# Expert layers of a four-layer transformer: every token through every expert, or only the chosen pairs

## The chip, the cores and the metric

The kernel runs on one NeuronCore of a Trainium2 chip. The metric is the device time of one execution in microseconds (us), the median over several runs. A time in a profile row comes from one profiled execution, counted from its span's start.

## The reference, cut to what matters

The network keeps `x` (2048 tokens of 128 features) through four layers, each an attention part and a feed-forward part. Three feed-forward parts choose among experts; the sizes stand in the comments.

```python
# L1_ffn: 7 experts of 352 hidden, top 2, and one expert that all tokens share
probs = softmax(x @ wr.T + rb); scores, idx = top_k(probs, 2)
scores = scores / scores.sum(-1, keepdims=True)
out = expert(x, sg, su, sd)
for e in range(7): out += w[..., e:e + 1] * expert(x, rg[e], ru[e], rd[e])   # w: scores, 0 where not chosen
# expert(h, g, u, d) = (silu(h @ g.T) * (h @ u.T)) @ d.T
# L2_ffn: the same with 8 experts of 256 hidden, top 2, and a shared one
# L3_ffn: 4 experts of 512 hidden, the best one with weight 1, no shared one
```

## The kernel before, in words

The program is a chain of phases. A phase opens a block for each engine, the engines meet by semaphores, and a barrier of all engines ends it (line 333). Activations live in SBUF: `x` as 16 tiles of 128 tokens, `hT` the normalized tokens turned with features on partitions, `fw` the weights of one feed-forward part, `xw` those of one attention part. All arithmetic of the expert layers is fp32.

`prepare` (lines 367 to 490) normalizes `x` into `xn` and turns it into `hT`. `moe_phase` is the expert layer. A unit is one piece of at most 128 hidden features of one expert for one group of 512 tokens: TensorE multiplies the gate and the up weights (stationary) with 512 columns of `hT` (lines 1158 and 1159), ScalarE takes silu out of PSUM (1196), VectorE multiplies the two (1224), and TensorE contracts the product with the down weights, four times 128 tokens (1168). After the last piece of an expert, VectorE adds its result to `x`, scaled per token by a router weight that is zero where the expert wasn't chosen (1241). TensorE expands unit k+1 before it contracts unit k. L1 has 4 groups of 8 experts of 3 pieces, 96 units; L2 4 of 9 of 2, 72; L3 4 of 4 of 4, 64.

`Routing` makes the router weights inside the same phase: 16 small matmuls (1021), then ranking by comparing all pairs of experts of a token on VectorE (1035 to 1066), spread in five parts between the first units. In L1 and L2 `NextNorm` normalizes for the next attention part inside the last group of units. The weights of the next attention part are fetched by SyncE at the start of the phase (448).

Of the kernel before, what the change touches and what calls it, by code (L numbers as in the profile page):

```python
# [14 lines left out]
P = 128  # L15
# [17 lines left out]
L3F_EXPERTS, L3F_HID = 4, 512  # L33
WARM = 4
# [5 lines left out]
def pieces(n):  # L40
# [20 lines left out]
    "L1f": [("gate", 8 * L1F_HID), ("up", 8 * L1F_HID), ("down", 8 * 3 * C), ("router", L1F_EXPERTS),  # L61
            ("rb_row", L1F_EXPERTS)],
    "L2f": [("gate", 9 * L2F_HID), ("up", 9 * L2F_HID), ("down", 9 * 2 * C), ("router", L2F_EXPERTS)],
    "L3f": [("wv2", L3F_EXPERTS * 2 * L3F_HID), ("down", L3F_EXPERTS * 4 * C), ("wq", C), ("wqr", C), ("wk", C),
# [3 lines left out]
CW = [("ident", P), ("before", 64)]  # L68
# [39 lines left out]
class Memory:  # L108


    def __init__(self, nc, ctx):
# [32 lines left out]
        self.identb = sb("identb", [P, P], BF16)  # L144
        self.onesb = sb("onesb", [P, P], BF16)
        self.key_mask = sb("key_mask", [P, B * SK], BF16)

    def hold_wide(self, nc, ctx, tag):
# [32 lines left out]
        self.pO = ps("pO", [P, 2, 2, P])  # L181
        self.pG = ps("pG", [P, 512])
# [235 lines left out]
def load_phase(nc, m, x, ctxT, wx, const):  # L418

    with Phase(nc, "load") as ph:  # L420
# [10 lines left out]
        @ph.block.vector  # L431
        def _(dve):
            dve.memset(m.onesb[:, :], 1.0)
            dve.memset(m.ones[:, :], 1.0)
            dve.memset(m.key_mask[:, :], 0.0)
            dve.wait_ge(loaded, 64)
            dve.tensor_copy(m.identb[:, :], m.k["ident"])


def fetch_sync(ph, fetch):  # L440

    if fetch is None:
# [560 lines left out]
class Routing:  # L1003

    PARTS = 5

    def __init__(self, ph, m, router, experts, keep, bias=None, softmax=True, eps=None):
        self.router, self.E, self.keep, self.bias, self.softmax, self.eps = router, experts, keep, bias, softmax, eps
        self.scored, self.shifted, self.exped = (ph.sem(n) for n in ("router_scored", "router_shifted", "router_exped"))
        self.steps = ph.sem("router_steps")  # L1010
        E = experts
        self.p, self.weight = m.scores16[:, :, 0:E], m.weight[:, :, 0:E]
        self.logits = m.pG[:, 0:TILES * E].rearrange("p (t e) -> p t e", e=E)
        flat = wide(m.o)
        self.more, self.same = (flat[:, n * 1024:n * 1024 + TILES * E * E].rearrange("p (t e f) -> p t e f", e=E, f=E)
                                for n in range(2))

    def pe(self, pe, m):
        E = self.E
        for t in range(TILES):  # L1020
            last = pe.matmul(m.pG[:, t * E:(t + 1) * E], m.hT[:, t * P:(t + 1) * P], self.router, start=True, stop=True)  # L1021
        last.then_inc(self.scored, 1)

    def act(self, act):
        if self.softmax:
            act.wait_ge(self.shifted, 1)
            act.activation(self.p, self.p, ACT.Exp).then_inc(self.exped, 1)

    def dve(self, dve, m, st, part):
        E, p, wt, rank = self.E, self.p, self.weight, m.rank[:, :, 0:self.E]  # L1030
        other = p.unsqueeze(2).broadcast_to([P, TILES, E, E])
        if part == 0:
            dve.wait_ge(self.scored, 1)
            if self.bias is None:
                st.done(dve.tensor_copy(p, self.logits))
            else:
                st.done(dve.tensor_tensor(p, self.logits, row(self.bias, TILES), ALU.add))
            if self.softmax:
                st.done(dve.tensor_reduce(m.sum[:, :], p, AX_X, ALU.max))
                dve.tensor_tensor(p, p, each(m.sum[:, :], E), ALU.subtract).then_inc(self.shifted, 1)  # L1040
        if part == 1:
            if self.softmax:
                dve.wait_ge(self.exped, 1)
                st.done(dve.tensor_reduce(m.var[:, :], p, AX_X, ALU.add))
                st.done(dve.reciprocal(m.rstd[:, :], m.var[:, :]))
                st.done(dve.tensor_tensor(p, p, each(m.rstd[:, :], E), ALU.mult))
            st.done(dve.tensor_tensor(self.more, other, each(p, E), ALU.is_gt))
        if part == 2:
            before = m.k["before"].rearrange("p (e f) -> p e f", f=8)[:, 0:E, 0:E].unsqueeze(1).broadcast_to(
                [P, TILES, E, E])  # L1050
            st.done(dve.tensor_tensor(self.same, other, each(p, E), ALU.is_equal))
            st.done(dve.tensor_tensor(self.same, self.same, before, ALU.mult))
        if part == 3:
            st.done(dve.tensor_tensor(self.more, self.more, self.same, ALU.add))
            st.done(dve.tensor_reduce(rank, self.more, AX_X, ALU.add))
        if part == 4:
            if not self.softmax:
# [1800 lines left out]
```

## Time before and how to read the profile before

| what | value |
|---|---|
| median of 3 runs | 2914.54 us |
| lowest and highest run | 2911.52 and 2919.23 us |
| span of the profiled execution | 2918.0 us |
| its own time beside the span | not listed apart |
| TensorE busy | 2365.1 us, 81% of the span |
| VectorE, ScalarE, GpSimd busy | 1608.4, 1263.6, 921.0 us |
| DMA, mean over the span | 19 GB/s |

PE is TensorE's matmuls, PEld its weight loads (they overlap), DVE VectorE, ACT ScalarE, POOL GpSimd, SP SyncE; a q behind a name is that engine's queue. L1168 is line 1168. An fp32 matmul stands as two matmul records, and the records of neighbours overlap, so cadences are read from starts. A row of idle time names what ended it behind an arrow.

### The profile page before, as it was taken

Reading aid. Unit: us, or ns where it says so; the run is one execution under the profiler, and the core shown is the slowest. Engines: PE = TensorE matmul, PEld = TensorE weight load, DVE = VectorE, ACT = ScalarE, POOL = GpSimd, SP = SyncE. Lnnn points to the kernel's source line nnn. Section 1 sums busy time; section 2 is a strip of 40 time slices with the busy share of each in tenths; the row PEclk is TensorE's granted clock in tenths of the full one; section 3 lists DMA queues with packets and bytes.
Section 4 is the critical chain, followed back from the end, with each engine's and each line's share of the span. In section 5 each row is a group of like instructions: output and inputs, shape, how many; then the busy total and the mean of one; then the engine's idle time right before and its main releaser. Section 6 shows DMA issues by size and latency. Waiting matters only on the chain. (4 is left out here: it accounts for less than half of the span.)

```text
span 2918.0 us, 43741 instructions
## 1 busy us (share of the span) xinstructions
PE 2365.1 (81%) x15615; PEld 1451.1 (50%) x15616; DVE 1608.4 (55%) x3761; ACT 1263.6 (43%) x2872; POOL 921.0 (32%) x907
## 2 busy tenths in 40 slices
PE   3973677767765887999669799789999998399798
PEld 1432355435631223666447666456666665255565
DVE  5766664476456775434555454545555554666433
ACT  1652465346623675222124322256666665135221
POOL 2312773177302330000000000057767776054000
PEclk9986899889976998999879799989999999689799
DMA  5620000000005230000010000010000000042000
GB/s 140 79 24 6 1 1 1 0 1 1 1 1 113 41 48 1 15 1 1 1 49 1 7 24 1 8 56 1 1 1 1 1 1 1 11 48 33 1 1 15
DMA packets 49828, 54.05 MB, mean 19 GB/s; under 512 B 9264, under 2 KB 47920, under 8 KB 48720
## 3 DMA queue, kind: packets, MB, share of 16 engines
q1 hardware_dynamic: 42992, 41.68, 8.3%
q0 software_dynamic: 4896, 8.81, 0.9%
q8 instruction: 127, 2.08, 0.3%
q10 hardware_dynamic: 1728, 0.79, 0.2%
q14 instruction: 85, 0.70, 0.1%
HBM read 24.25 MB, written 1.05 MB: 9 GB/s over the span
## 5 line engine op out<-in xcount | busy, mean ns | idle before, releaser
L2067 POOL TENSOR_SCALAR L3x_prob<-L3x_prob,L3x_inverse 128x512 f32<-128x512 f32 x256 | 395.5, 1562 | 182.6 <-DVE L3x_inverse L2245 182.6
L1224 DVE TENSOR_TENSOR W_probT<-W_prob,W_pS 128x512 f32<-128x512 f32 (+1 forms) x232 | 159.3, 687 | 341.7 <-ACT W_prob L1196 339.6
L1196 ACT ACTIVATE W_prob<-W_pS 128x512 f32<-128x512 f32 (+1 forms) x232 | 138.4, 596 | 463.1 <-PE W_pS L1159 463.0
L1168 PEld LDWEIGHTS W_pT<-fw,W_probT 128*128 128x128 f32 (+1 forms) x1856 | 242.9, 191 | 115.9 <-issue 105.1
L1168 PE MATMUL W_pT<-fw,W_probT 128*128 128x128 f32 (+1 forms) x1856 | 245.5, 275 | 3.1 <-DVE W_probT L1224 3.1
L2207 DVE CUSTOM_DVE_ANT_0 L3x_prob<-L3x_pS,L3x_mask_now 128x512 f32<-128x512 f32 x256 | 166.0, 686 | 147.4 <-PE L3x_pS L2075 147.4
L1158 PE MATMUL W_pS<-hT,fw 128*128 128x512 f32 (+1 forms) x464 | 240.8, 601 | 0.0
L1159 PE MATMUL W_pS<-hT,fw 128*128 128x512 f32 (+1 forms) x464 | 239.3, 597 | 0.0
L2152 ACT ACTIVATE L3x_prob<-L3x_prob,L3x_row_top 128x512 f32<-128x512 f32 x256 | 183.2, 716 | 73.0 <-DVE L3x_row_top L2207 73.0
L871 DVE TENSOR_REDUCE L1x_row_top<-L1x_pS 128x2 f32<-128x1024 f32 x128 | 155.2, 1223 | 63.0 <-PE L1x_pS L686 62.4
L815 ACT ACTIVATE L1x_prob_by_key<-L1x_pX 128x512 f32<-128x512 f32 x256 | 146.2, 597 | 91.0 <-PE L1x_pX L693 87.5
L2088 PE MATMUL L3x_pT<-const,L3x_prob 128*128 128x128 f32 x1024 | 137.0, 277 | 10.3 <-POOL L3x_prob L2067 10.3
L1159 PEld LDWEIGHTS W_pS<-hT,fw 128*128 128x128 f32 (+1 forms) x464 | 87.2, 188 | 114.6 <-issue 114.6
L2062 POOL CAST L3x_mask_now<-key_mask 128x512 f32<-128x512 bf16 x8 | 4.9, 613 | 403.1 <-POOLq L333 403.1
L2075 PE MATMUL L3x_pS<-L3x_kT,L3x_qT 64*128 64x512 f32 x512 | 129.0, 623 | 0.0
L1591 ACT ACTIVATE L0f_prob<-L0f_prob,L0f_row_top 128x128 f32<-128x128 f32 (+1 forms) x256 | 106.5, 422 | 50.9 <-DVE L0f_row_top L1650 50.8
L2088 PEld LDWEIGHTS L3x_pT<-const,L3x_prob 128*128 128x128 f32 x1024 | 115.6, 142 | 24.8 <-POOL L3x_prob L2067 14.7
L2144 PE MATMUL L3x_pO<-L3x_probT,L3x_v 128*64 128x256 f32 x1024 | 126.8, 390 | 0.7 <-ACT L3x_o_turned L2193 0.7
L1840 POOL MEMSET L2x_o_pair<- 128x256 f32 x1 | 0.3, 316 | 366.8 <-POOLq L333 366.8
L1517 PE MATMUL L0f_pG<-fw,hT 128*128 128x512 f32 x128 | 78.8, 747 | 41.7 <-DVE L0f_qT L1697 19.2
L693 PE MATMUL L1x_pX<-L1x_query_stack,L1x_key_stack 53*128 53x256 bf16 x512 | 99.3, 288 | 15.9 <-DMA L1x_key_stack<-key_mask 11.8
L2214 DVE COPY L3x_probT<-L3x_pT 128x512 f32<-128x512 f32 x128 | 88.5, 691 | 39.1 <-PE L3x_pT L2088 39.0
(380 smaller groups left out, 5056.5 us busy)
## 6 DMA issues: line engine op xcount, KB each, us to landing
L0x_key_stack<-xw SPq DMA_DIRECT2D x48, 128.0 KB
L1x_key_stack<-xw SPq DMA_DIRECT2D x96, 64.0 KB
L3f_stacks<-L3f_qk_part SPq DMA_DIRECT2D x96, 64.0 KB
fw<-in_f_L3f SPq DMA_DIRECT2D x1, 4483.5 KB, 14.1
fw<-in_f_L1f POOLq DMA_DIRECT2D x1, 4359.0 KB, 15.2
fw<-in_f_L0f POOLq DMA_DIRECT2D x1, 3890.0 KB, 14.7
fw<-in_f_L2f SPq DMA_DIRECT2D x1, 3460.0 KB, 12.0
L0x_query_stack<-xw SPq DMA_DIRECT2D x42, 64.0 KB
```

Source lines behind the costliest of these rows:

```text
L815: act.activation(m.prob[:, n % 8, 2 * half:2 * half + 2, :], m.pX[:, half, :].rearrange("p (c n) -> p c n", n=S), ACT.Exp).then_inc(a.expe ...
L871: dve.tensor_reduce(m.top[:, g % 3, at:at + 2], m.pS[:, j % 2, :].rearrange("p (t k) -> p t k", k=SK), AX_X, ALU.max, negate=True).then_in ...
L1158: pe.matmul(prod[0:size, k % 2, :], gate(n % PIECES), moving, start=True, stop=True)
L1159: pe.matmul(prod[0:size, 2 + k % 2, :], up(n % PIECES), moving, start=True, stop=True).then_inc(expanded, 1)
L1168: last = pe.matmul(m.pT[:, order % 2, t * C:(t + 1) * C], hidden[0:size, k % 2, t * P:(t + 1) * P], down(i), start=i == 0 and t == 0, stop ...
L1196: act.activation(gated[0:size, k % 2, 0:GROUP], prod[0:size, k % 2, :], func, bias=bias).then_inc(activated, 1)
L1224: ins = dve.tensor_tensor(out, gate, up, ALU.mult)
L2067: pool.tensor_scalar(prob(u, h, t), prob(u, h, t), m.inverse[:, u % 2, h, t:t + 1], None, ALU.mult).then_inc(a.normed, 1)
L2075: last = pe.matmul(m.pS[:, 2 * t + h, :], m.qT[at:at + WIDE, u % 3, t * P:(t + 1) * P], m.kT[at:at + WIDE, u % 3, :], start=True, stop=True)
L2088: last = pe.transpose(m.pT[:, half, (c * QT + t) * P:(c * QT + t + 1) * P], prob(u, h, t)[:, at:at + P], m.k["ident"])
L2152: act.activation(prob(u, h, t), prob(u, h, t), ACT.Exp, scale=-1.0, bias=m.top[:, u % 2, h, t:t + 1], accum_out=m.total[:, u % 2, h, t:t + ...
L2207: dve.tensor_tensor_reduce(prob(u, h, t), m.pS[:, 2 * t + h, :], m.mask_now[:, b % 2, :], -1.0, 3.0e38, ALU.add, ALU.min, accum_out=m.top[ ...
```

## The change

The three expert layers no longer pass every token through every expert. A new class `Dispatch` ranks the experts and gives each chosen pair of token and expert a slot: pairs are grouped by expert, and each expert's group is padded to whole tiles of 128 rows. `most_tiles` fixes how many tiles there are whatever the router says: 38 in L1, 39 in L2, 19 in L3. GpSimd scatters the rows (128 features, a row number, a share) into a table `sent` in HBM with indirect DMAs of 128 rows each, 32, 32 and 16 of them. SyncE loads the table tile by tile into a ring of 8. For each tile TensorE turns the rows, multiplies them (stationary) with the expert's gate and up weights (moving), turns the hidden rows back, and multiplies with the down weights. The weights' place in `fw` is in a register that TensorE loads from a table for each tile (`value_load`). VectorE scales the result by the share, GpSimd scatters it home into `answer` in HBM with one indirect DMA a tile, and at the end SyncE loads `answer` back and VectorE adds it to `x`. The shared expert of L1 and L2 keeps the old form (12 and 8 units) while the rows are sent.

`Routing`, `NextNorm` and the expert weights inside `moe_phase` go. L1 and L2 get a `prepare` phase behind the expert layer for the norm that `NextNorm` did. The constants grow from 192 to 416 columns, and the tables are filled with blank rows (12,288 in all, by three DMAs of SyncE from HBM to HBM) during the second attention phase of L0's feed-forward part.

```diff
+def most_tiles(experts, keep):
+    return (keep * TOK + experts * (P - 1)) // P
...
+class Dispatch:
...
+    def count_pe(self, pe, m):
+        pe.wait_ge(self.enrolled, 1)
+        pe.matmul(m.pO[:, 0:(TILES + 1) * E], m.aboveb[:, :], m.member[:, :, :].rearrange("p t e -> p (t e)"), ...)
+        for t in range(TILES):
+            last = pe.matmul(m.pO[...], m.onesb[:, :], m.member[:, t:t + 1, :].broadcast_to([P, n, E]), ...)
+        last.then_inc(self.counted, 1)
...
+    def place_dve(self, dve, m, st):
+        dve.wait_ge(self.counted, 1)
...
+        dve.tensor_copy(m.slot[:, :, :], m.share[:, :, :]).then_inc(self.placed, 1)
...
+def routed_phase(nc, m, name, mail, w, src, hidden, ...):
...
+        def _(sp):
+            if fetch is not None:
+                sp.dma_start(*fetch).then_inc(fetched, 16)
+            sp.wait_ge(sent, 16 * K * TILES)
+            for j in range(J):
+                if j >= RING:
+                    sp.wait_ge(left[j % RING], 16 * (j // RING))
+                sp.dma_start(m.arrived[:, j % RING, :], mail.sent[j * P:(j + 1) * P, :]).then_inc(arrived[j % RING], 16)
+            for n in range(RING):
+                sp.wait_ge(left[n], 16 * ((J - n + RING - 1) // RING))
+            for g in range(GROUPS):
+                for k in range(K):
+                    sp.dma_start(m.back[:, k, g * GT:(g + 1) * GT, :], mail.answer[at:at + GROUP, :]...)
...
+        def _(pool):
+            pool.wait_ge(copied, K)
+            pool.wait_ge(route.placed, 1)
+            for k in range(K):
+                for t in range(TILES):
+                    pool.indirect_dma_start(out=mail.sent[:, :], out_offset=...m.slot[:, k, t:t + 1]...,
+                        in_=m.staged[:, k, t, :], in_offset=None).then_inc(sent, 16)
+            for j in range(J):
+                pool.wait_ge(answered, j + 1)
+                pool.indirect_dma_start(out=mail.answer[:, :], ...
+                    in_=m.leaving[:, j % RING, :], in_offset=None).then_inc(left[j % RING], 16)
...
+            def turn(j):
+                pe.wait_ge(arrived[j % RING], 16 * (j // RING + 1))
+                if j >= 1:
+                    pe.wait_ge(taken, j)
+                pe.transpose(m.pO[:, 0:P], m.arrived[:, j % RING, 0:C], m.k["ident"]).then_inc(turned, 1)
...
+            def shrink(j, r):
+                pe.wait_ge(hidden_taken, j + 1)
+                if j >= 1:
+                    pe.wait_ge(answered, j)
+                for i in range(N):
+                    last = pe.matmul(m.pG[:, 0:C], m.hidT[:, j % 2, i * P:(i + 1) * P],
+                                     weights(r, 2 * hidden + i * C, C), start=i == 0, stop=i == N - 1)
...
+            route.score_pe(pe, m)
+            route.count_pe(pe, m)
+            for u in range(U):
+                expand(u)
+                if u > 0:
+                    contract(u - 1)
...
+            pe.wait_ge(route.listed, 1)
+            for j in range(-1, J + 2):
+                if j + 1 < J:
+                    turn(j + 1)
+                    owner[j + 1] = pe.value_load(m.table[0:1, j + 1:j + 2], min_val=0, max_val=(E - 1) * stride)
+                if 0 <= j < J:
+                    grow(j, owner[j])
+                if 0 <= j - 1 < J:
+                    flip(j - 1)
+                if 0 <= j - 2:
+                    shrink(j - 2, owner.pop(j - 2))
...
+        def _(act):
+            for k in range(K):
+                act.activation(m.staged[:, k, :, 0:C], src[:, :, :], ACT.Copy).then_inc(copied, 1)
+            route.exp_act(act)
...
+            for j in range(J + 1):
+                if j < J:
+                    act.activation(m.fired[:, j % 2, 0:hidden], gate_bank(j), ACT.Silu).then_inc(fired, 1)
+                if j >= 1:
+                    act.activation(m.hidT[:, (j - 1) % 2, 0:N * P], m.pT[:, (j - 1) % 2, 0:N * P], ACT.Copy)...
...
+        def _(dve):
+            route.rank_dve(dve, m, st)
+            if softmax:
+                route.share_dve(dve, m, st)
+            route.place_dve(dve, m, st)
+            route.list_dve(dve, m, st, J)
...
+            for j in range(-1, J + 2):
+                if j + 1 < J:
+                    take(j + 1)
+                if 0 <= j < J:
+                    cross(j)
+                if 0 <= j - 2:
+                    answer(j - 2)
+            for g in range(GROUPS):
+                dve.wait_ge(returned[g], 16 * K)
+                for k in range(K):
+                    ins = dve.tensor_tensor(here, here, wide(m.back[:, k, g * GT:(g + 1) * GT, :]), ALU.add)
```

## Rows read from the trace of the kernel before

**Rows 1.** Windows of the three expert stages: start and end, length, busy time by engine, clock, DMA.

```profile
1167.66:1434.80 267.14, 260.72 (x1200) 163.79 (x1200) 114.76 (x278) 67.46 (x112) 0.00 (x0) 0.98 0.02 5
1675.00:1883.05 208.05, 200.32 (x912) 128.34 (x912) 104.11 (x271) 53.28 (x88) 0.00 (x0) 0.97 0.03 11
2734.87:2911.80 176.93, 174.47 (x800) 111.82 (x800) 65.16 (x136) 39.49 (x65) 0.00 (x0) 0.98 0.00 1
```

**Rows 2.** Groups of instructions, whole span: busy, mean ns, idle before and what ended it.

```profile
L1224 DVE TENSOR_TENSOR W_probT<-W_prob,W_pS 128x512 f32<-128x512 f32 (+1 forms) x232 | 159.3, 687 | 341.7 <-ACT W_prob L1196 339.6 <-issue 1.8
L1196 ACT ACTIVATE W_prob<-W_pS 128x512 f32<-128x512 f32 (+1 forms) x232 | 138.4, 596 | 463.1 <-PE W_pS L1159 463.0
```

**Rows 3.** Timeline of TensorE in L1's steady state: start, length, records.

```profile
1414.92 1.05 PE L1168 MATMUL W_pT<-fw,W_probT 128*128 128x128 f32 x8
...
1415.81 1.02 PE L1158 MATMUL W_pS<-hT,fw 128*96 128x512 f32 x2
...
1416.67 1.02 PE L1159 MATMUL W_pS<-hT,fw 128*96 128x512 f32 x2
...
1417.53 1.05 PE L1168 MATMUL W_pT<-fw,W_probT 128*128 128x128 f32 x8
```

**Rows 4.** Timeline of weight loads: eight fp32 transposes of 128x128 in L3's attention.

```profile
2106.94 0.86 PEld L2088 LDWEIGHTS L3x_pT<-const,L3x_prob 128*128 128x128 f32 x8
```

**Rows 5.** Timeline of L1's router: scores on TensorE, then ranking on VectorE.

```profile
1167.71 4.99 PE L1021 MATMUL W_pG<-fw,hT 128*128 128x7 f32 x32 [1.50 <-PEq L333]
...
1172.74 0.28 DVE L1037 TENSOR_TENSOR scores<-W_pG,fw 128x112 f32<-128x112 f32 x1 [5.80 <-PE W_pG L1021]
...
1178.47 0.97 DVE L1047 TENSOR_TENSOR o<-scores 128x784 f32<-128x784 f32 x1
...
1185.31 0.21 DVE L1060 TENSOR_SCALAR rank<-rank 128x112 f32<-128x112 f32 x1
```

**Rows 6.** The same of L2, then of L3.

```profile
1675.04 6.97 PE L1021 MATMUL W_pG<-fw,hT 128*128 128x8 f32 x32 [1.50 <-PEq L333]
...
1689.59 1.22 DVE L1051 TENSOR_TENSOR o<-scores 128x1024 f32<-128x1024 f32 x1
...
2734.91 5.43 PE L1021 MATMUL W_pG<-fw,hT 128*128 128x4 f32 x32 [1.49 <-PEq L333]
...
2745.11 0.42 DVE L1047 TENSOR_TENSOR o<-scores 128x256 f32<-128x256 f32 x1
```

**Rows 7.** Groups of GpSimd's DMA issues: busy, mean ns of one.

```profile
L641 POOL DMA_DIRECT2D L1x_query_stack<-L1x_top_row x64 | 35.2, 552 | 42.0 <-DVE L1x_top_row L856 42.0
L623 POOL DMA_DIRECT2D fw<-in_f_L1f x1 | 0.6, 616 | 0.0
```

**Rows 8.** DMA issues: queue, count, KB each, median us from issue to landing.

```profile
xw<-in_x_L3x SPq DMA_DIRECT2D x1, 2124.0 KB, 8.9
...
L1x_query_stack<-L1x_top_row POOLq DMA_DIRECT2D x64, 2.0 KB, 2.5
...
out<-x SPq DMA_DIRECT2D x1, 1024.0 KB, 5.1
...
mask_u<-in_mask_b SPq DMA_DIRECT2D x1, 4.0 KB, 1.6
```

**Rows 9.** Timeline of L1's `prepare`: its first instruction, and the next phase's first.

```profile
1156.07 1.28 ACT L356 ACT_TABLE_LOAD   x1 [6.33 <-PEq L333]
...
1167.66 0.35 SPq L448 DMA_DIRECT2D xw<-in_x_L2x  x1
```

**Rows 10.** Windows of three attention stages, for TensorE's clock: columns as in Rows 1.

```profile
860.00:1155.00 295.00, 228.65 (x2044) 82.65 (x2042) 197.77 (x230) 162.87 (x304) 89.12 (x162) 0.85 0.30 50
...
1895.00:2480.00 585.00, 561.04 (x3524) 352.09 (x3524) 299.41 (x840) 362.71 (x831) 399.70 (x264) 0.98 0.02 9
2480.00:2735.00 255.00, 177.40 (x2047) 107.84 (x2044) 157.11 (x349) 82.47 (x169) 77.96 (x160) 0.79 0.22 27
```

More of the change, by code:

```diff
@@ L67 @@
 }
-CW = [("ident", P), ("before", 64)]
+CW = [("ident", P), ("before", 64), ("above", P), ("full", TILES), ("order", 48), ("home", 2 * TILES)]
+def most_tiles(experts, keep):
+    return (keep * TOK + experts * (P - 1)) // P
 def width(table):
@@ L1000, in _ @@
                 dve.tensor_copy(groups[n], m.banks[:, n % 4, :]).then_inc(odd_copied, 1)
[L1003 to L1057, printed above, removed]
-                st.done(dve.tensor_scalar(wt, rank, self.keep - 0.5, None, ALU.is_lt))
-                return
-            st.done(dve.tensor_scalar(rank, rank, self.keep - 0.5, None, ALU.is_lt))
-            st.done(dve.tensor_tensor(wt, rank, p, ALU.mult))
-            st.done(dve.tensor_reduce(m.sum[:, :], wt, AX_X, ALU.add))
-            if self.eps is not None:
-                st.done(dve.tensor_scalar(m.sum[:, :], m.sum[:, :], self.eps, None, ALU.add))
-            st.done(dve.reciprocal(m.rstd[:, :], m.sum[:, :]))
-            st.done(dve.tensor_tensor(wt, wt, each(m.rstd[:, :], E), ALU.mult))
@@ L1143, in moe_phase @@
         biased = ph.sem("biased")
-        fetch_sync(ph, fetch)
-        routing = None if router is None else Routing(ph, m, *router[0], **router[1])
-        norm = NextNorm(ph) if then_norm else None
         groups = [(g, n) for g in range(GROUPS) for n in range(units)]
-        late = lambda g, n: norm is not None and g == GROUPS - 1 and n >= 0
         @ph.block.tensor
@@ L2665, in _, with build @@
             sp.wait_ge(stored, 16)
-def build(nc, x, ctxT, mask_f, mask_b, wx, wf, const, out):
+def build(nc, x, ctxT, mask_f, mask_b, wx, wf, const, blank, out):
     with ExitStack() as ctx:
         m = Memory(nc, ctx)
+        mail = {n: Mail(nc, n, experts, keep) for n, experts, keep in (
+            ("L1f", L1F_EXPERTS, 2), ("L2f", L2F_EXPERTS, 2), ("L3f", L3F_EXPERTS, 1))}
         load_phase(nc, m, x, ctxT, wx, const)
@@ L2758, in tall, with lapped @@
         return v.reshape(n, P, -1).transpose(1, 0, 2).reshape(P, -1)
+    def lapped(v):
+        full = [v[a:b] for a, b in zip(range(0, v.shape[0] - P + 1, P), range(P, v.shape[0] + 1, P))]
+        left = v.shape[0] % P
+        if left:
+            full.append(np.concatenate([np.zeros((P - left, v.shape[1]), v.dtype), v[-left:]]))
+        return np.concatenate(full, axis=1)
     def chunks(v):
@@ L2847 @@
     arrays["ctxT"] = np.ascontiguousarray(a["ctx_1024"].reshape(B * SK, C).T)
+    for keep, experts in ((1, L3F_EXPERTS), (2, L2F_EXPERTS)):
+        n = most_tiles(experts, keep) * P
+        arrays[f"blank{keep}"] = np.zeros((n, ROW), f)
+        arrays[f"blank{keep}"][:, ID] = (keep * TOK + np.arange(n, dtype=np.int32)).view(f)
     arrays["mask_f"] = np.ascontiguousarray(a["mask_BxS2_ff1"].reshape(1, B * SK))
```

483 lines of the change are left out of this document (331 added, 152 removed).

## The prediction, made before the change was run

> **What bounds the kernel now.** I read the windows by stage first. The three expert stages hold 652.0 us of the span (267.1, 208.1 and 176.9), and in each TensorE is busy for 96 to 99% of the window at a granted clock of 0.97 to 0.98, while GpSimd does nothing [rows 1]. Next come the groups of instructions: ScalarE and VectorE wait for TensorE, for 463 and 342 us, so neither is the limit [rows 2]. Then the timeline, for the cadence of a unit: two contractions start 2.61 us apart [rows 3], and 96, 72 and 64 such units make 250.6, 187.9 and 167.0 us. An expand is four matmul records in 1.72 us, so one fp32 matmul of 512 columns takes about 0.855 us; a contraction is eight records in 0.89, so one of 128 columns takes 0.22 [rows 3]. An fp32 transpose of 128x128 takes 0.107 us, eight in 0.86 [rows 4]. The stages are bound by arithmetic on TensorE alone.
>
> The sum is made against the profiled span, 2918.0 us. No other time of that execution is listed; it lies 0.12% over the median of 2914.54, and the end result is scaled by that.
>
> **What the change takes from TensorE.** The dense stages work on 7, 8 and 4 experts times 16 tiles of tokens: 112, 128 and 64 tile-expert pairs. The new ones work on 38, 39 and 19, whatever the router says. The price of one is not the same, because weights now move and rows are turned twice. L1: one transpose in, two matmuls of 352 columns (0.855 x 352/512 = 0.59 each), three transposes, three matmuls of 128 columns: 0.11 + 1.18 + 0.32 + 0.65 = 2.25 us. L2: 0.11 + 0.86 + 0.21 + 0.43 = 1.61. L3: 0.11 + 1.71 + 0.43 + 0.86 = 3.11. ScalarE and VectorE have less per tile (ScalarE two instructions of at most 512 columns, 0.60 each [rows 2]) and their waits lie a turn of the loop back, so they hide under TensorE.
>
> To this comes what `value_load` and the register-addressed matmuls cost. Before shows neither. Below, it is nothing: the load for tile j+1 stands ahead of the matmuls of tile j, which use the register loaded a turn earlier, and the sequencer can run ahead of the array. Above, it is a full trip to memory with the array idle: the smallest transfer from memory took 1.6 us [rows 8]. I take 0.4 a tile, near the lower end because work is queued on both sides of the load. The periods are then 2.65, 2.0 and 3.5 us. (The Trainium skill, "DMA: Bandwidth & Descriptors", section "Latency and other measured facts", gives a floor of about 600 ns for a register load from memory. If all of it were exposed, the sum below would be 20 us higher. No row of before shows it.)
>
> **What it adds.** Each stage becomes a chain of steps, most of which stood under TensorE's work before.
>
> 1. *Routing, until slots are known.* L1's scores take 5.1 us from the first matmul to the first VectorE instruction [rows 5]. The ranking was spread under units; now it stands alone, and TensorE waits behind it: five instructions of 0.97, one of 0.21, seven of about 0.27, and gaps, 7.5 us [rows 5]. Then 17 small matmuls on a slow clock, at 4.99/32 = 0.156 each 2.6 us, and eight small VectorE steps, 2.6. Slots stand at 17.8 us. L2 has scores of 7.0 and big steps of 1.22, so 21.1; L3 scores of 5.5, steps of 0.42 and no softmax, so 13.4 [rows 6]. ScalarE's copies into `staged` (2 of 2048 columns, four times 0.60 each [rows 2]) end under the scores.
>
> 2. *Sending.* 32, 32 and 16 indirect DMAs, one behind the other on GpSimd. Before has none. A direct one of GpSimd keeps it for 0.55 us, and one that covers all 128 partitions for 0.62 [rows 7]; that is the lower end. The upper end is 3.0: issue, then wait until the data has landed, 2.5 us from issue with the small ones [rows 8], rounded with the issue. I take 1.2, twice the direct one, because 128 indices must be read and 128 addresses formed; the step from few to 128 partitions costs almost nothing, so I stay near the lower row. That is 38.4, 38.4 and 19.2 us. The shared expert's 12 and 8 units run meanwhile and would end at about 53 and 46 us, earlier than the rows are there, so they cost nothing as long as a scatter takes over 0.9 us in L1.
>
>    Here a rule speaks against the change. The rows show 2.5 us to landing for 2 KB [rows 8]. The Trainium skill ("DMA: Bandwidth & Descriptors", "Anatomy of one DMA — SWDGE (gpsimd) path") puts a fixed 2.0 us on each DMA of GpSimd plus its bytes over 436 GB/s, mostly completion. If 66 KB scatters didn't overlap, each would by it take 2.15 us and the total would be some 95 us above mine; if they overlap, as the page says issued DMAs can, mine stands. The row agrees with the fixed part and can't tell which.
>
> 3. *First tile.* Last landing, issue, load: 2.4 + 0.4 + 2.4 = 5.2 us by the small landings [rows 8]. The first tile is there at 61.4, 64.7 and 37.8 us.
>
> 4. *The loop.* J + 2 periods, 40 x 2.65 = 106, 41 x 2.0 = 82, 21 x 3.5 = 73.5, and 3 each for the first chain and a cold clock: 109, 85, 76.5. GpSimd's scatter of 1.2 fits in each period. A ring slot turns in four periods plus about 6.4 us of issue, landing and load, against eight periods: it binds below 1.6.
>
> 5. *Home.* Last scatter 1.2, landing 2.4, issue 0.4, 2 MB back in 10 us and the last adds 0.8: 14.8 in L1 and L2; 1 MB in 6 and 10.8 in L3 (1 MB took 5.1, 2.1 MB 8.9 [rows 8]). SyncE waits for all scatters before it loads anything.
>
> 6. *The norm.* A `prepare` phase of 11.6 us [rows 9] behind L1 and L2, in place of a tail already inside the old windows. Phase ends add 1.0 each.
>
> L1: 61.4 + 109 + 14.8 + 1 + 11.6 = 197.8. L2: 64.7 + 85 + 14.8 + 1 + 11.6 = 177.1. L3: 37.8 + 76.5 + 10.8 + 1 = 126.1. Together 501.0 in place of 652.0, so 151 us less. Elsewhere: the blank rows (6.4 MB in rows of 520 B; 2048 rows of 512 B took 5.1 us, so some 35 us) move under an attention phase in which SyncE is otherwise free; uncovered they would cost those 35. Larger constants and one copy at the start, 0.5. That is 2767.5 of profiled time, or 2765 as a median.
>
> **The rivals.**
>
> *A. Scatters go one at a time (slower).* GpSimd spends issue plus landing, 3.0 us, on each. Sends cost 1.8 x 80 = 144 more, L1's period becomes 3.0 (+14), L2's 3.0 (+41), the homes +5: 204 more, 2968. From about 2.65 us a scatter the change loses. For it: every send is on the path, 80 of them. Against: before's GpSimd is free again after 0.55 us while the same transfer lands at 2.5 [rows 7, 8]. 8%.
>
> *B. TensorE stands still for each register load.* 1.6 in place of 0.4 on 102 periods: +122, 2888. For it: three loads and up to six register-addressed matmuls are new. Against: the queue order above. 12%.
>
> *C. The clock stays low in the loops (slower).* Waits between short bursts could keep the array at 1.2 GHz. Then periods are 4.5, 3.2 and 6.2: +74, +49, +57 = 180 more, 2945; it needs five sixths of the loops at the low clock to lose. The rows speak against most of it: with TensorE busy 70% of a stage the mean clock was 0.79, with 78% 0.85, with 96% 0.98 [rows 10], and a loop at the low clock is busier by that. (The Trainium skill, "TensorE: Matmul & The Clock Gate", section "HAM oscillation — how this bites in real kernels", describes this loss for bursts with DMA waits between; by it the gaps at sends and returns would be followed by slow starts, which I have as 3 us a stage.) 5%.
>
> *D. Both unknowns at their lower ends.* Scatter 0.62, register 0. L1: rows are there at 42.8 but the shared expert ends at 53; 53 + 93 + 14.2 + 12.6 = 172.8. L2: 46.1 + 69 + 14.2 + 12.6 = 141.9. L3: 28.5 + 68.3 + 10.2 + 1 = 108.0. Together 422.7, 229 less: 2689, or 2686 as a median. 18%.
>
> *E. Scatter and register both dear, about halfway.* 2.0 and 1.0 give +64 +61 and some 5 at the homes: 2895; worse ends pass the old time. 5%.
>
> *F. The arithmetic doesn't shrink.* Excluded: the number of tiles is fixed.
>
> **How the numbers follow.** My own case (scatter 0.9 to 1.6, register up to 0.8) has 52%, D 18, B 12, A 8, C 5, E 5. The likeliest gives 2765, its own range 2715 to 2815. From D to B, 2675 to 2890 leaves out A, C, half of E and a part of D, some 20%. Within 0.3% (9 us, about what this measurement can tell from no change) lie only edges of B and E, 3%. Slower are A, C and part of E: 14%. The rest is faster, 83%.
>
> **What would show it.** In the new profile: GpSimd's indirect DMAs at about 1.2 us; the first turned tile 61, 65 and 38 us into its phase, with TensorE idle before it; starts of the gate matmuls 2.65, 2.0 and 3.5 us apart; adds that end some 15 us after the last scaling; windows of about 186, 165 and 126 us before the new `prepare`. I am wrong if scatters start over 2.6 us apart (A), if TensorE's idle time in the loop stands before register-addressed instructions and exceeds 1 us a tile (B), or if the clock there is under 0.6 (C).

## The result and the profile after

The changed kernel takes 2718.78 us (median of 4 runs, 2716.45 to 2724.34) against 2916.6 us for the kernel before in the same comparison: a ratio of 0.932, 95% interval 0.930 to 0.935. The profiled span is 2714.7 us, 203.3 less than before. The forecast was 2765 with a range of 2675 to 2890, faster at 83%; the time lies 46 us under the forecast, inside the range and at the lower edge of the likeliest case's own 2715 to 2815.

The windows by stage of the changed kernel, columns as in [rows 1]: L1's expert layer and its `prepare`, the same for L2, then L3's expert layer.

```profile
1162.95:1332.08 169.13, 130.36 (x725) 96.58 (x725) 67.94 (x170) 45.96 (x94) 67.24 (x71) 0.87 0.21 62
1332.08:1343.71 11.63, 3.68 (x16) 3.28 (x16) 8.40 (x45) 5.64 (x12) 0.00 (x0) 0.53 0.00 0
1585.30:1741.50 156.20, 104.46 (x496) 67.21 (x496) 61.59 (x170) 37.29 (x91) 68.25 (x72) 0.81 0.25 75
1741.50:1753.20 11.70, 3.67 (x16) 3.27 (x16) 8.40 (x45) 5.64 (x12) 0.00 (x0) 0.53 0.00 1
2596.50:2708.60 112.10, 69.61 (x372) 47.61 (x372) 32.47 (x84) 23.93 (x40) 35.74 (x36) 0.79 0.14 42
```

The five add up to 460.8 us, in place of 652.1 [rows 1]: 191.4 of the 203.3 are here. TensorE is no longer the bound of the whole stage: it is busy for 77, 67 and 62% of it, and GpSimd, idle before, works 36 to 68 us in each.

GpSimd's groups in L1 (busy, mean ns of one, idle before and what ended it): the sends, and the scatters home. They answer to [rows 7].

```profile
L1322 POOL DMA_INDIRECT L1f_answer<-L1f_leaving,L1f_arrived x38 | 36.2, 953 | 61.4 <-DVE L1f_leaving L1460 61.4
L1317 POOL DMA_INDIRECT L1f_sent<-L1f_staged,L1f_slot x32 | 30.8, 962 | 26.5 <-DVE L1f_slot L1234 17.1 <-issue 9.4
```

A send keeps GpSimd for 0.96 us and the next starts 0.30 us later (9.4 us of "issue" over 31 gaps): one in 1.26 us, where the forecast had 1.2. The DMA issues of the same stage, with the median time from issue to landing at the end, answer to [rows 8]:

```profile
L1f_arrived<-L1f_sent SPq DMA_DIRECT2D x38, 65.0 KB, 1.8
L1f_back<-L1f_answer SPq DMA_DIRECT2D x8, 256.0 KB, 4.8
...
L1f_sent<-L1f_staged,L1f_slot POOLq DMA_INDIRECT x32, 2.3
```

A send lands 2.3 us after its issue, so two are in flight at 1.26 us apart. (The Trainium skill, "DMA: Bandwidth & Descriptors", section "Anatomy of one DMA — SWDGE (gpsimd) path", has 2.0 us and the bytes over 436 GB/s for a DMA of GpSimd; for these 65 KB that makes an estimate of 2.15 us. The landing agrees, and the starts show that this is a latency and not the distance between two.)

Next the timeline of TensorE, L1 then L2: the first turned tile, and starts of the gate matmul in the steady loop, beside [rows 3].

```profile
1223.73 0.45 PE L1355 MATMUL L1f_pO<-const,L1f_arrived 128*128 128x128 f32 x1 [13.60 <-DMA L1f_arrived<-L1f_sent]
...
1230.88 0.76 PE L1367 MATMUL L1f_pS<-fw,L1f_tokens_turned 128*128 x2
...
1233.17 0.77 PE L1367 MATMUL L1f_pS<-fw,L1f_tokens_turned 128*128 x2
...
1658.27 1.02 PE L1364 MATMUL L2f_pS<-fw,L2f_tokens_turned 128*128 x2
...
1660.17 1.12 PE L1364 MATMUL L2f_pS<-fw,L2f_tokens_turned 128*128 x2
...
1661.90 1.02 PE L1364 MATMUL L2f_pS<-fw,L2f_tokens_turned 128*128 x2
```

TensorE stands idle for 13.6 us until the first tile has come, 60.8 us into L1's phase. Gate matmuls then start 2.29 us apart in L1, by turns 1.90 and 1.73 in L2. The windows of L1's loop, its start and the rest (columns as in [rows 1]):

```profile
1223.70:1230.00 6.30, 5.36 (x10) 2.97 (x11) 1.31 (x4) 0.46 (x1) 0.00 (x0) 0.50 0.27 65
1230.00:1316.50 86.50, 85.75 (x523) 67.75 (x521) 38.51 (x109) 31.76 (x75) 35.21 (x37) 1.00 0.18 52
```

After the idle stretch the granted clock is 0.50 (1.2 GHz) for the first 6.3 us, then 1.00 (2.4 GHz) to the end of the loop. Last, the timeline of the way home in L1:

```profile
1316.54 0.35 DVE L1460 TENSOR_SCALAR L1f_leaving<-L1f_pG,L1f_arrived 128x128 f32<-128x128 f32 x1 [1.22 <-PE L1f_pG L1383]
1317.16 0.95 POOL L1322 DMA_INDIRECT L1f_answer<-L1f_leaving,L1f_arrived  x1 [0.61 <-DVE L1f_leaving L1460]
1319.59 5.62 SPq L1303 DMA_DIRECT2D L1f_back<-L1f_answer  x8
...
1327.80 2.93 DVE L1498 TENSOR_TENSOR x<-x,L1f_back 128x512 f32<-128x512 f32 x4 [0.38 <-DMA L1f_back<-L1f_answer]
1332.08 1.28 ACT L404 ACT_TABLE_LOAD   x1 [17.53 <-PEq L381]
```

The last scaling ends at 1316.9, the last addition at 1330.7, the next phase begins at 1332.1.

**Step by step**, forecast and measured, in us (L1 / L2 / L3):

| step | forecast | measured |
|---|---|---|
| slots known, from the phase's start | 17.8 / 21.1 / 13.4 | 16.4 / 20.5 / 10.3 |
| first send to end of last | 38.4 / 38.4 / 19.2 | 40.2 / 40.1 / 22.0 |
| first turned tile, from the start | 61.4 / 64.7 / 37.8 | 60.8 / 64.7 / 36.5 |
| loop, to the end of the last scaling | 109 / 85 / 76.5 | 93.2 / 77.3 / 66.0 |
| home, with the phase's end | 15.8 / 15.8 / 11.8 | 15.2 / 14.3 / 9.6 |
| `prepare` | 11.6 / 11.6 / none | 11.6 / 11.7 / none |
| sum | 197.8 / 177.1 / 126.1 | 180.8 / 167.9 / 112.1 |

Of the 40.2 us between the sums, 34.0 are in the loops. Theory: the sends and the chain around them are priced about rightly, and the one term that was far off is the 0.4 us a tile for the register.

### The profile page after: what moved, and what is told of

Same layout as the page of the kernel before. It is cut to its first block and busy times, and to the rows that moved or that the text cites. A ratio compares the mean times of both kernels' runs of the same rounds, so it can differ in the third digit from the quotient of the medians.

```text
span 2714.7 us, 41908 instructions
## 1 busy us (share of the span) xinstructions
PE 2029.2 (75%) x14328; PEld 1260.0 (46%) x14329; DVE 1503.1 (55%) x3591; ACT 1222.1 (45%) x2855; POOL 1092.5 (40%) x1086
## 5 line engine op out<-in xcount | busy, mean ns | idle before, releaser
L922 DVE TENSOR_REDUCE L1x_row_top<-L1x_pS 128x2 f32<-128x1024 f32 x128 | 155.2, 1223 | 57.7 <-PE L1x_pS L737 57.0
L866 ACT ACTIVATE L1x_prob_by_key<-L1x_pX 128x512 f32<-128x512 f32 x256 | 146.1, 597 | 85.9 <-PE L1x_pX L744 82.0
L1730 PE MATMUL L0f_pG<-fw,hT 128*128 128x512 f32 x128 | 78.8, 747 | 41.7 <-DVE L0f_qT L1910 19.2
L737 PE MATMUL L1x_pS<-L1x_key_stack,L1x_query_stack 51*128 51x512 bf16 x256 | 99.4, 432 | 11.2 <-DMA L1x_key_stack<-key_mask 8.6
L744 PE MATMUL L1x_pX<-L1x_query_stack,L1x_key_stack 53*128 53x256 bf16 x512 | 98.5, 286 | 11.4 <-DMA L1x_key_stack<-key_mask 8.2
L922 DVE TENSOR_REDUCE L0x_row_top<-L0x_pS 128x2 f32<-128x1024 f32 x64 | 78.0, 1223 | 43.4 <-PE L0x_pS L737 42.8
L2780 ACT ACTIVATE L3f_prob_by_key<-L3f_pX 128x512 f32<-128x512 f32 x96 | 53.9, 595 | 104.9 <-PE L3f_pX L2654 102.4
L541 PE MATMUL W_pS<-const,xn 128*128 128x128 f32 x112 | 25.5, 422 | 99.6 <-DVE xn L429 99.6
L866 ACT ACTIVATE L0x_prob_by_key<-L0x_pX 128x512 f32<-128x512 f32 x128 | 73.2, 596 | 55.6 <-PE L0x_pX L744 55.1
L1677 POOL TENSOR_TENSOR L0f_prob<-L0f_prob,L0f_inverse 128x256 f32<-128x256 f32 x64 | 46.3, 723 | 110.8 <-DVE L0f_inverse L1879 110.8
L2357 PEld LDWEIGHTS L3x_pO<-L3x_probT,L3x_v 128*64 128x64 f32 x1024 | 68.5, 137 | 39.9 <-issue 12.4
L752 PE MATMUL L1x_pO<-L1x_prob_by_key,L1x_value_ones 128*9 128x256 f32 x1024 | 84.0, 404 | 1.1 <-ACT xn L860 1.1
L2288 PEld LDWEIGHTS L3x_pS<-L3x_kT,L3x_qT 64*128 64x128 f32 x512 | 44.5, 188 | 79.3 <-issue 79.3
## 6 DMA issues: line engine op xcount, KB each, us to landing
fw<-in_f_L2f SPq DMA_DIRECT2D x1, 3460.0 KB, 11.9
```

Source lines behind the costliest of these rows:

```text
L737: return pe.matmul(m.pS[:, j % 2, t * SK:(t + 1) * SK], m.qS[at:at + rows, b % 3, a.chunk(h), t * P:(t + 1) * P], m.kS[at:at + rows, b % 3 ...
L744: return pe.matmul(m.pX[:, c // 2, c % 2 * S:(c % 2 + 1) * S], m.kS[at:at + rows, b % 3, a.chunk(h), c * P:(c + 1) * P], m.qS[at:at + rows ...
L866: act.activation(m.prob[:, n % 8, 2 * half:2 * half + 2, :], m.pX[:, half, :].rearrange("p (c n) -> p c n", n=S), ACT.Exp).then_inc(a.expe ...
L922: dve.tensor_reduce(m.top[:, g % 3, at:at + 2], m.pS[:, j % 2, :].rearrange("p (t k) -> p t k", k=SK), AX_X, ALU.max, negate=True).then_in ...
L2288: last = pe.matmul(m.pS[:, 2 * t + h, :], m.qT[at:at + WIDE, u % 3, t * P:(t + 1) * P], m.kT[at:at + WIDE, u % 3, :], start=True, stop=True)
L2357: last = pe.matmul(m.pO[at:at + WIDE, 0:S], m.v[:, p % 5, t, at:at + WIDE], probT(p, h)[:, t, :], start=t == 0, stop=t == KT - 1)
```

## The experiments

Ratios are to the kernel before; the change itself has 0.9323 [0.9301, 0.9345].

**Every send twice**

```diff
+                    pool.indirect_dma_start(
+                        out=mail.copy[:, :], out_offset=bass.IndirectOffsetOnAxis(ap=m.slot[:, k, t:t + 1], axis=0),
+                        in_=m.staged[:, k, t, :], in_offset=None).then_inc(sent, 16)
...
-            sp.wait_ge(sent, 16 * K * TILES)
+            sp.wait_ge(sent, 32 * K * TILES)
```

> Every one of the 80 sends is followed by a second one of the same rows to a buffer that nothing reads. Theory 1, GpSimd's sends stand one behind the other on the path at 0.96 us busy and 0.30 us to the next: 80 x 1.26 = 101 us more, about 2820 us; the first turned tile comes 101, 105 and 57 us into its phase instead of 60.8, 64.6 and 36.5. Theory 2, the first tile is set by something else that ends at the same time (the shared expert, the landings): less than 30 us more.

2821.1 us, ratio 0.967 [0.965, 0.969], 102 us more than the change. L1's score matmuls start at 1165.9 here; the line of the first of each doubled pair, and that of the turned tiles (minimum, median, maximum in ns, first and last start):

```profile
L1318 POOL DMA_INDIRECT L1f_sent<-L1f_staged,L1f_slot x32: 954/957/1077, 1183.3 to 1261.7; - x32
...
L1359 PE MATMUL L1f_pO<-const,L1f_arrived x38: 272/273/447, 1267.3 to 1352.4; 128*128 128x128 f32 x38
```

The first tile comes at 101.4, 102.9 and 58.8 us, 101 us later in sum. Theory 1 holds: each send is paid in full, at 1.26 us. (Besides, the score matmuls took 2.1 us less in L2 and 2.2 more in L3 than with the change, since they met another granted clock; the two cancel.)

**Without the shared expert**

```diff
-    units = [(g, i) for g in range(GROUPS) for i in range(N)] if shared else []
+    shared, units = False, []
```

> The shared expert of layers 1 and 2 is left out (its 12 and 8 units, and its part of the output). Theory 1, it is hidden under the sends: no more than 3 us either way, the first turned tiles still 61 and 65 us into their phases, and a few tiles more at the low clock. Theory 2, it is on the path, or VectorE's work for it slows GpSimd's sends: at least 10 us less, up to the 47 us that TensorE works on it.

2725.8 us, ratio 0.935 [0.933, 0.937]. L2's and L1's turned tiles (their phases start at 1585.6 and 1163.2):

```profile
L1355 PE MATMUL L2f_pO<-const,L2f_arrived x39: 272/273/447, 1650.2 to 1720.4; 128*128 128x128 f32 x39
...
L1355 PE MATMUL L1f_pO<-const,L1f_arrived x38: 272/273/448, 1224.0 to 1309.0; 128*128 128x128 f32 x38
```

L1's first tile comes 60.8 us into its phase and L2's 64.6, as with the shared expert. Leaving out 20 units of work gains nothing, and sends beside VectorE's products are no slower than alone (median 958 ns in both). Theory 1.

**The register: five runs.** The first loads it just before its use, the second has no register, the third only loads it, the fourth only addresses with one loaded once, the fifth loads all of a layer's registers before the loop, between the shared expert's units.

```diff
# late_load
                     turn(j + 1)
-                    owner[j + 1] = pe.value_load(m.table[0:1, j + 1:j + 2], min_val=0, max_val=(E - 1) * stride)
                 if 0 <= j < J:
+                    owner[j] = pe.value_load(m.table[0:1, j:j + 1], min_val=0, max_val=(E - 1) * stride)
# fixed_weights; load_only keeps the load and does not use it
+                    owner[j + 1] = (j + 1) * E // J * stride
...
-        return w["experts"][:, at:(E - 1) * stride + at + n][:, ds(r, n)]
+        return w["experts"][:, at + r:at + r + n]
# address_only
+            one = pe.value_load(m.table[0:1, 0:1], min_val=0, max_val=(E - 1) * stride)
...
+                    owner[j + 1] = one
# loads_ahead, between the units and once more ahead of the loop
+                for j in range(len(owner), min(upto, J)):
+                    owner[j] = pe.value_load(m.table[0:1, j:j + 1], min_val=0, max_val=(E - 1) * stride)
```

> The register load of a tile is moved from a turn ahead to just before the matmuls that use it. Theory 1, the load takes a trip to memory that the lead of a turn hides: 0.3 to 1.2 us of idle TensorE before each gate matmul, 95 tiles, 30 to 115 us more. Theory 2, a register load costs nothing worth naming wherever it stands: less than 6 us more.

> No register is loaded: each tile takes its weights at an address fixed in the program, so the choice of the expert by the router is left out for the arithmetic. Theory 1, the registers cost at most 0.05 us a tile and the 0.25 us that L2's period stands above its arithmetic come from the wait for VectorE's product: 0 to 6 us less, L2 still at 1.85 us a tile. Theory 2, what stands above the arithmetic is the registers' cost: L2 at 1.61 us a tile and 12 us less or more.

> The register is loaded for each tile but not used: weights stand at addresses fixed in the program, so the router's choice is left out for the arithmetic. If the load is what L2 pays for, L2 stays at 1.85 us a tile (about as long as with the change); if the register-addressed matmuls are, L2 goes to 1.61 to 1.65 and 9 us go, as with no registers at all. L1 and L3 move by less than 1 us in both.

> One register is loaded once a layer and addresses the weights of every tile, so all tiles use the expert of the first; the loads in the loop are gone. The mirror of the run before it: if the loads are what L2 pays for, L2 goes to 1.61 to 1.65 us a tile and 9 us go; if the addressing is, L2 stays at 1.85.

> All registers of a layer are loaded before its loop, between the shared expert's units or under the sends; the loop's matmuls use them as before. Theory 1, in L2 the sequencer stands for the load in each turn, and that alone put its period 0.2 us over its arithmetic: gate matmuls 1.61 to 1.65 us apart in L2, 8 to 9 us less in all, L1 less by 0.5 and L3 unchanged. Theory 2, load and addressing cost together and the addressing keeps its part: L2 at 1.75 or more.

L2's gate matmul by its line (39 tiles, two records each; first and last start). The change:

```profile
L1364 PE MATMUL L2f_pS<-fw,L2f_tokens_turned x78: 592/595/1214, 1651.9 to 1722.8; 128*128 x78
```

loaded late:

```profile
L1364 PE MATMUL L2f_pS<-fw,L2f_tokens_turned x78: 592/595/1215, 1656.6 to 1727.5; 128*128 x78
```

no register:

```profile
L1364 PE MATMUL L2f_pS<-fw,L2f_tokens_turned x78: 592/595/1062, 1655.7 to 1718.4; 128*128 128x512 f32 x78
```

only loaded:

```profile
L1364 PE MATMUL L2f_pS<-fw,L2f_tokens_turned x78: 592/595/1215, 1656.1 to 1723.6; 128*128 128x512 f32 x78
```

only addressed:

```profile
L1364 PE MATMUL L2f_pS<-fw,L2f_tokens_turned x78: 592/595/1093, 1652.8 to 1715.4; 128*128 x78
```

loaded ahead of the loop:

```profile
L1364 PE MATMUL L2f_pS<-fw,L2f_tokens_turned x78: 592/595/1097, 1655.2 to 1719.6; 128*128 x78
```

That is 70.9, 70.9, 62.7, 67.5, 62.6 and 64.4 us. In L1 the same distance is 85.8 with the change and 85.3 without registers, in L3 57.7 and 57.6. So registers cost 8.2 us in L2 and 0.6 in L1 and L3 together, and theory 1 of `fixed_weights`, that the wait for VectorE's product makes L2's excess, falls. In `late_load` the load stands at the same place of TensorE's queue as with the change, between the turning and the gate matmuls; what it loses is the lead of a turn, and that makes no difference at all (70.9 twice), against what I expected of it. `load_only` lies between its two cases: a load alone costs 4.8.

The trace also times a load. Its line, with the change in L2 and, in `loads_ahead`, in L3, where 19 loads follow each other:

```profile
L1401 PEldq TENSOR_LOAD <-L2f_table x39: 295/299/310, 1650.0 to 1719.9; - x39
...
L1395 PEldq TENSOR_LOAD <-L3e_table x19: 293/299/309, 2607.7 to 2619.3; - x19
```

The load is 0.30 us long. Two more records of the same line belong to it (FUSED_REGOPS and SEQ_ASSERT), and the next load starts 0.64 us after it (11.6 us over 18 gaps). So a load has 0.64 us on TensorE's queue. Of that and the addressing together, 0.22 us a tile shows in L2's loop; the rest passes while the array works.

`address_only` leaves out more than the loads. Each matmul with a register in its address has arithmetic of its own in front (FUSED_REGOPS); for L2's gate matmul, with the change and with one register for all tiles:

```profile
L1364 PEldq FUSED_REGOPS  x39: 42/42/47, 1651.8 to 1722.0; - x39
...
L1364 PEldq FUSED_REGOPS  x1: 42/42/42, 1652.6 to 1652.6; - x1
```

With one register it is done once a layer. So `address_only` shows that matmuls with a register in their address are no slower themselves; the arithmetic is tested by `loads_ahead`, which keeps all 39. Behind the first six periods its gate matmuls start 1.64 us apart, as without registers (1.64), against 1.73 with the load alone and 1.83 with the change; the 1.7 us that its distance is longer lie in the first six (11.4 us against 9.9). Addressing and its arithmetic cost nothing that shows as long as no load stands in the loop. The load costs 4.8 us by itself, and the arithmetic, which `load_only` does not have, 3.4 more beside it.

The medians: 2724.6 (ratio 0.933 [0.932, 0.935]), 2709.8 (0.928 [0.925, 0.930]), 2718.2 (0.932 [0.929, 0.934]), 2714.8 (0.932 [0.930, 0.933]) and 2717.3 (0.932 [0.930, 0.934]). Only the second is clear of the change. `loads_ahead` is 7.2 us shorter in L2, 1.4 in L1 and 1.9 in L3, from first turned tile to the start of the last scaling, and its median does not show it; its profile has 4.6 us more ahead of L1 and 3.8 more between L2 and L3, in code that is the same.

**The order on TensorE's queue**

```diff
                 if 0 <= j < J:
                     grow(j, owner[j])
+                if 0 <= j - 2:
+                    shrink(j - 2, owner.pop(j - 2))
                 if 0 <= j - 1 < J:
                     flip(j - 1)
-                if 0 <= j - 2:
-                    shrink(j - 2, owner.pop(j - 2))
```

> On TensorE's queue the last matmuls of tile j-2 now stand ahead of the transposes of tile j-1, in each turn of the loop. Theory 1, the register work of L2 shows only because the wait for VectorE's product in front of those transposes holds the sequencer, which then is late with the next gate matmul; with other work ahead of the wait the product is there in time: L2 at 1.63 to 1.70 us a tile, 6 to 9 us less; L1 and L3 unchanged at 2.30 and 3.18. Theory 2, the sequencer itself needs 1.85 us for the instructions of one tile: L2 stays at 1.85, no gain.

2726.4 us, ratio 0.936 [0.933, 0.938]; L2's gate matmuls:

```profile
L1364 PE MATMUL L2f_pS<-fw,L2f_tokens_turned x78: 592/595/1215, 1653.2 to 1726.0; 128*128 x78
```

72.8 us in place of 70.9, 1.91 a tile in place of 1.87. The idle time that the profile puts to VectorE's product ahead of the transposes' weight loads goes from 5.5 to 0.6 us, and the loop gets no shorter. That wait was not what held L2. Theory 2 is nearer: with a load and its address arithmetic in each turn L2 needs some 1.85 to 1.9 us in either order. That the sequencer is what needs them is argued from the runs on the register, not shown here.

**L3's residual ahead of the ranking**

```diff
+            if residual is not None:
+                dve.tensor_tensor(wide(m.x), wide(m.x), wide(residual), ALU.add).then_inc(added, 1)
+                dve.wait_ge(added, 1)
             route.rank_dve(dve, m, st)
```

(The same three lines go where they stood, behind the table of owners.)

> L3's addition of the residual (one VectorE instruction of 2.27 us that stands beside the first send) is moved ahead of the ranking, where VectorE waits 4.6 us for the scores. Theory 1, the first send of L3 takes 3.01 us in place of 0.96 because VectorE works on SBUF at the same time: it falls to 1.0 and the first turned tile comes 34.5 us into the phase in place of 36.5, 2 us less in all. Theory 2, the first send is long for a reason of its own (a first use): it stays at 3.0.

The change, timeline of L3's first send and of what stands beside it:

```profile
2607.46 2.27 DVE L1475 TENSOR_TENSOR x<-x,xn 128x2048 f32<-128x2048 f32 x1
2607.66 3.01 POOL L1317 DMA_INDIRECT L3f_sent<-L3e_staged,L3e_slot  x1 [10.89 <-DVE L3e_slot L1234]
```

With the addition early, the line of L3's sends:

```profile
L1317 POOL DMA_INDIRECT L3f_sent<-L3e_staged,L3e_slot x16: 954/958/1064, 2604.9 to 2624.0; - x16
```

The longest send is 1.06 us. In the change the addition ends 2.07 us after the send began; 2.07 and 0.96 make 3.03, and the send took 3.01: it waited for VectorE. Theory 1. (The Trainium skill, "SBUF — State Buffer", section "SBUF: two separate sides", says that VectorE and GpSimd share a pair of ports, which an instruction of VectorE with two SBUF inputs holds for its whole length against an operation of GpSimd that reads SBUF. The trace agrees: this addition has two such inputs and held the send for 2.07 us; L1's products have one input in PSUM, and the sends beside them take 0.96.) Turned tiles start 35.0 us into the phase in place of 36.4. The median, 2720.1 (ratio 0.934 [0.932, 0.936]), can't show 1.4 us.

**Warming TensorE**

```diff
+            pe.wait_ge(near, 16)
+            for n in range(6):
+                pe.matmul(m.pG[:, :], m.k["ident"], m.hT[:, 0:512], start=True, stop=True)
```

> Six fp32 matmuls of 512 columns, whose result is overwritten, run on TensorE from the landing of the seventh send from the end, so that the array works up to the first tile. With the change the granted clock is 0.50 for the first 6 us of a loop. Theory 1, the first tiles then run at the high clock: first turned tile to the last answer 1.5 to 2.5 us shorter in each layer, 4 to 7 us in all. Theory 2, the first periods are long because of the chain between the engines and not the clock: less than 1 us a layer.

2717.5 us, ratio 0.932 [0.930, 0.934]. (`near` is the semaphore of the seventh send from the end.) Timeline of TensorE: the warming matmuls, the first turned tile and the first gate matmul, L1 then L2.

```profile
1213.57 7.08 PE L1402 MATMUL L1f_pG<-hT,const 128*128 128x512 f32 x12 [3.77 <-DMA L1f_sent<-L1f_staged,L1f_slot]
1223.10 0.33 PE L1357 MATMUL L1f_pO<-const,L1f_arrived 128*128 128x128 f32 x1 [2.45 <-DMA L1f_arrived<-L1f_sent]
...
1224.85 1.53 PE L1369 MATMUL L1f_pS<-fw,L1f_tokens_turned 128*128 x2 [0.39 <-DVE L1f_tokens_turned L1452]
...
1638.11 8.31 PE L1402 MATMUL L2f_pG<-hT,const 128*128 128x512 f32 x12 [14.60 <-DMA L2f_sent<-L2f_staged,L2f_slot]
1647.34 0.33 PE L1357 MATMUL L2f_pO<-const,L2f_arrived 128*128 128x128 f32 x1 [0.92 <-DMA L2f_arrived<-L2f_sent]
...
1649.15 1.12 PE L1366 MATMUL L2f_pS<-fw,L2f_tokens_turned 128*128 x2 [0.64 <-DVE L2f_tokens_turned L1452]
```

In L2 the clock stays up and the loop is 1.7 us shorter. In L1 and L3 the clock had risen sooner, so the six matmuls ended sooner and left 2.5 us idle. The first turned tile still meets the high clock there, and the first gate matmul the low one (1.53 us for its two records in L1, 0.76 later on), so nothing is gained. Windows of these two moments in L1 (columns as in [rows 1]):

```profile
1223.00:1223.50 0.50, 0.33 (x1) 0.14 (x1) 0.00 (x0) 0.00 (x0) 0.00 (x0) 1.00 0.64 158
1224.50:1225.00 0.50, 0.15 (x1) 0.16 (x1) 0.29 (x1) 0.00 (x0) 0.00 (x0) 0.50 0.63 147
```

Theory 1 is right in the one layer of three in which the warming reaches the tile.

**The blank rows uncovered**

```diff
+            sp.wait_ge(route.placed, 1)
+            sp.dma_start(*mail.blank).then_inc(blanked, 16)
             sp.wait_ge(sent, 16 * K * TILES)
...
-            pool.wait_ge(route.placed, 1)
+            pool.wait_ge(blanked, 16)
```

(The three transfers no longer stand under L0's attention.)

> The cover of the blank rows is taken away: each layer writes its own blank rows once its slots are known, and its sends wait for them. The forecast priced them at 35 us if uncovered, from rows of 512 bytes. Theory 1, that price: about 2754 us. Theory 2, by the trace with the change, where the 6.2 MB of the three transfers moved in about 20 us under the attention phase: 20 us and about 2 us of landing for each, some 26 us more, about 2745. Theory 3, the engines' queues hide part of it (the sends are prepared while the blanks move): less than 15 us.

2746.1 us, ratio 0.941 [0.939, 0.943], 27 us more. L1's transfer, from the DMA issues:

```profile
L1f_sent<-in_blank SPq DMA_DIRECT2D x1, 2470.0 KB, 10.0
```

Theory 2. The first turned tiles come 10.2, 9.8 and 4.2 us later than with the change, 24 in sum. The cover in the change is worth 24 to 27 us, not the 35 of the forecast: that was scaled up from 1024 KB in 5.1 us, while L1's 2470 KB landed in 10.0, and 2124 KB took 8.9 before [rows 8].

**Three edits together**: `loads_ahead`, `warm_start`, `add_early`.

> Three edits together: registers loaded ahead of the loop, six matmuls that warm the clock before the first tile, and L3's residual added ahead of the ranking. If they add up: 9 + 5 + 2 = 16 us less than with the change alone, about 2703 us. If warming is worth nothing, 2708; if the loads now delay the shared expert or the first tile, no gain in L1 and L2.

2710.3 us (2701.1 to 2717.4), ratio 0.930 [0.928, 0.932], profiled span 2699.3. From first turned tile to the start of the last scaling its loops take 92.3, 67.2 and 62.2 us against 92.8, 76.9 and 65.7 with the change, 13.7 of the 16 us expected. L3's first send is short here too (1.07 us), but its scores met the low clock and took 7.0 us in place of 4.7, so its first tile comes no sooner. The median is 8.5 lower, but the two intervals overlap: faster than the change by the profile, not settled by the medians.

**Where the other 12 us came from.** Outside the expert stages the profile after is 11.9 us shorter, in code that did not change but for the blank rows' transfers and the larger constants. One such stretch, the start of L3's causal attention, by windows: the kernel before,

```profile
2527.62:2585.13 57.51, 38.77 (x234) 19.36 (x235) 34.61 (x44) 6.33 (x11) 22.29 (x38) 0.55 0.39 42
```

and the changed kernel.

```profile
2396.34:2449.87 53.53, 32.78 (x235) 16.87 (x235) 34.65 (x44) 6.22 (x11) 22.41 (x38) 0.67 0.38 45
```

The same instructions, 4.0 us apart, at a granted clock of 0.55 and 0.67. Over all 13 profiles with the change in them, L1's first score matmul starts between 1161.2 and 1168.1 us (before: 1167.7 [rows 5]), and L3's comes 856.4 to 863.4 us after the start of L2's last addition. The profile of the change has 1163.0 and 856.4. So the 12 us are within what two executions of the same code differ by, and where it was followed the clock made it; the medians differ by 197.8 us, not 203.3.

## Why the prediction was right, and where it was off

The time lay inside the range and the mechanism held; of the sum's terms one was far too large, the register's.

- **What bounds the kernel.** Right: the stages were arithmetic on TensorE, and fewer tiles made them shorter. (Their three windows add up to 652.1 us, not 652.0.) The tiles' array time of 2.25, 1.61 and 3.11 us stands in the loops at 2.29, 1.63 (without loads) and 3.16.
- **Routing.** 1.4, 0.6 and 3.1 us too long. L3's 17 counting matmuls took 0.8 us, not 2.6. Its scores reached VectorE 4.8 us into the phase, not 5.5, and that was luck of the clock: at a granted clock of 0.76 they ran for 4.7 us, and in `no_shared`, at 0.50, the same matmuls ran for 7.0 and L3's first tile came 38.5 us into its phase.
- **Sending.** 1.2 forecast, 1.26 measured, on the path in full (`sends_twice`), the shared expert hidden under it (`no_shared`). The 0.8 to 0.9 us from the slots to the first send were not in the sum. In L3, 2.05 us for the first send came on top, from an instruction of VectorE that the forecast had not set beside it (`add_early`).
- **First tile.** Within 1.3 us in each layer; the landing chain was 3.2 to 3.4 us and not 5.2, which made up for the sends. That the two cancel is luck.
- **The loop.** This is the step that was off: "I take 0.4 a tile". Over the 102 periods of the sum that is 40.8 us; measured are 8.8, of them 8.2 in L2. Of the two reasons given for a low price, the load's place a turn ahead is refuted: `late_load`, without that lead, costs nothing. The other, that the sequencer runs ahead of the array, is borne out: a load has 0.64 us on the queue, and in L1 and L3 the array's 2.25 and 3.11 us a tile leave nothing of it to be seen, while L2's 1.61 leave 0.22. That the length of the array's work decides this fits the three loops; no run changed that length alone. (The Trainium skill, "DMA: Bandwidth & Descriptors", section "Latency and other measured facts", has some 600 ns for a register load; by it, exposed, the sum was 20 us higher. The trace agrees with the figure, 0.64 us from one load to the next, and not with its being exposed, which is at most 0.22.)
- **Home and norm.** The way home was 4.3 us too long in sum, the norm right to 0.1.
- **Blank rows.** Hidden, as forecast; their price uncovered is 24 to 27 us and not 35.
- **Rivals.** A falls: scatters overlap, 1.26 us against 2.3 to landing. (The 95 us beside it, for 2.15 us a scatter, come to 85 by the sum's own terms.) B falls: no layer's mean period is more than 0.26 over its arithmetic. C falls: the granted clock is 1.00 in L1's loop after the first 6 us; the low clock at the loop's start, for which the forecast had 3 us a layer together with the first chain, is there. (The Trainium skill, "TensorE: Matmul & The Clock Gate", section "HAM oscillation — how this bites in real kernels", warns of slow starts behind DMA waits; the 0.50 agrees.) D was half right: the register was near its lower end, the scatter was not, and the time lies between D's 2686 and the likeliest 2765. E falls with B.

Open: how the load and the address arithmetic, each covered or half covered alone, come to cost 8.2 together; that the two share one queue, whose spare time in L2's turn they use up, is argued and not shown. Not tried: one layer changed alone.

## What to carry to other kernels

When a stage of dense work becomes a chain of steps, price each step that its old cover no longer hides, and find the one that repeats on a single queue: here 80 scatters at 1.26 us, 100 us of the 461. A cost that repeats per tile on the busy engine's own queue (here 0.64 us for a load) can pass under that tile's work if the work is long enough, so compare it with the shortest loop, not with the mean. An edit worth under 10 us, in a program whose untouched stretches vary by 7 us, is read from the stage's rows and not from the median. A test edit can take out more than its name says: count the instructions left in its trace, as with the address arithmetic of `address_only`.

## What was not expected of the hardware

- An indirect DMA of 128 rows of 520 B holds GpSimd for 0.96 us, against a direct one's 0.55 to 0.62 [rows 7], and the next follows after 0.30.
- One addition of VectorE with both inputs in SBUF held GpSimd's send for 2.05 us; products of 0.69 us with an input in PSUM held none.
- A register load has 0.64 us on TensorE's queue. In these loops it cost next to nothing where the array has 2.25 or 3.11 us of work in the turn (0.6 us over 57 tiles), and 0.13 us a tile where it has 1.61, or 0.22 with the address arithmetic beside it.
- Warming matmuls helped only where they reached the tile: with 2.5 us of idle between, the granted clock was 1.00 for the first turned tile and 0.50 for the first gate matmul; with 0.9 us it stayed at 1.00.
